# A language-model tower on one core: preparation of the scan's and the feed-forward block's weights moved to earlier stages

### Which function is being tuned?

```python
h = h + attention(layernorm(h))                  # 8 heads
x = layernorm(h)
# feed-forward block with a router: 6 experts of 341 rows, weighted per sequence
probs = softmax(x.mean(axis=1) @ router_w.T)     # (64, 11)
w = top2(probs) @ partition_table                # (64, 6)
g = gelu(einsum('bsd,edf->ebsf', x, W1) + b1)
h = h + einsum('be,ebsd->bsd', w, einsum('ebsf,efd->ebsd', g, W2) + b2)
x = layernorm(h)
# state-space block ("scan"): two spectral bands (paths k), 16 states
dt = softplus(dt_proj); a = -exp(a_log)
hd = x @ input_proj                              # 128 -> 1024
decay = exp(a * mean(dt) * t)
Bt = einsum('kbld,dn->kbln', bands(hd) * dt, b_proj)
y = einsum('kbln,dn->kbld', causal_conv(Bt, decay), c_proj)
h = h + (einsum('k,kbld->bld', path_w, y) + hd * skip_proj) @ output_proj
h = h + attention_and_experts(h)                 # as before, not touched
```

### What was edited?

1. The feed-forward weights are loaded into `H2` once its token numbers have been used, and split on GpSimd in the last seven steps of attention. The zeroing of the padding becomes two small DMAs.
2. The scan's raw weights are loaded into the end of `H2` during attention. Softplus, rates, decays, the folded matrices and their operands are worked out in the router's stretch, between the groups, on ScalarE, VectorE and TensorE; the last copies and masks follow on VectorE in the first two groups of the feed-forward loop.
3. The first four up products come ahead of the router's last matmuls, whose results go to other PSUM banks (C and D in place of A and B).
4. The inverse roots of the layer norm before the scan are worked out on GpSimd in the feed-forward loop, two groups later, in place of ScalarE's copies of the statistics and one pass over all sequences at the scan's start.

Room for the moved tensors is found by laying out the arena anew (left out here). `peeled` is how many groups are written out ahead of the loop.

```diff
 sp:
-            sp.wait_ge(f_zeroed, 1)
+            sp.wait_ge(oh_ready, 2 * CHUNKS)
+            sp.dma_start(f1[:, 15, FFN_ROWS - 15 * P:P], empty[:, 0:16 * P - FFN_ROWS]).then_inc(ffn_in, 16)
...
+            sp.wait_ge(oh_ready, nb)
             sp.dma_start(ip_raw, io["L1_attn_input_proj"].rearrange("d (c p) -> d c p", p=P)).then_inc(late_in, 16)
...
-            sp.wait_ge(phase_done[1], 4)
 pool, attention step:
+                if isinstance(j, int) and nb - 5 <= j < nb - 1:
+                    part_of_weights(j - (nb - 5))
+                if isinstance(j, int) and j >= nb - 1:
+                    last_weights(j - (nb - 1))
+            def part_of_weights(k):
+                c = slice(4 * k, 4 * k + 4)
...
+                pool.tensor_copy(f2_hi[:, c], f2[:, c])
+                pool.drain()
+                pool.tensor_tensor(f2_lo[:, c], f2[:, c], f2_hi[:, c].bitcast(F32), ALU.subtract)
+            def last_weights(k):
+                if k == 0:
+                    pool.wait_ge(gw_done, 2 * nb)
+                    pool.tensor_copy(f1_hi, f1)
+                    pool.drain()
+                if k == 1:
+                    pool.wait_ge(xw_done, 2 * nb)
+                    pool.tensor_tensor(f1_lo, f1, f1_hi.bitcast(F32), ALU.subtract)
+                    pool.drain().then_inc(w_split, 1)
 pool, phase 1:
-            for w, hi in ((f1, f1_hi), (f2, f2_hi)):
-                pool.tensor_copy(hi, w)
...
+                    if c == 2 and ongroup(g - 2):
+                        b = at(4 * g - 8, 4)
+                        wait(pool, mvs_ready, g - 1, own=True)
+                        pool.tensor_scalar(ve4, mv4[:, :, 1], LN_EPS, None, ALU.add)
+                        pool.drain()
+                        pool.tensor_tensor(rstd[:, b], ve4, neg_half[:].broadcast_to([P, 4]), ALU.pow)
+                        pool.drain()
+                        pool.tensor_tensor(mrstd[:, b], mv4[:, :, 0], rstd[:, b], ALU.mult).then_inc(mv_kept, 1)
 dve:
+                if isinstance(g, int) and g == 3:
+                    step_sizes(dve)
+                if isinstance(g, int) and g == 5:
+                    decay_rate(dve)
-            run_groups(dve, to_columns, groups + 2, peeled=4)
+            run_groups(dve, to_columns, groups + 2, peeled=6)
...
+            def scan_weights(g, c):
+                if g == 0 and c == 3:
+                    dve.tensor_copy(state_w, D[:, P:2 * P + STATES])
...
+                if g == 0 and c == 7:
+                    dve.tensor_tensor(back8, D[:, 3 * P:4 * P].unsqueeze(1).broadcast_to([P, 8, P]), ...)
+                if g == 1 and c in (2, 5, 7, 11):
...
+                    dve.tensor_tensor(d4, d4, const("causal").unsqueeze(1).broadcast_to([P, 4, P]), ALU.mult)
 dve, phase 2:
-            state_space_weights(dve)
-            dve.wait_ge(c_factors, 1)
+            dve.wait_ge(mv_kept, groups)
 act, phase 1:
+            act.activation(soft1, soft0, ACT.Exp, scale=-1.0)
+            act.activation(rate, a_log, ACT.Exp)
+            act.drain()
+            act.activation(soft1, soft1, ACT.Ln, bias=1.0)
+            act.drain().then_inc(c_act, 1)
+            act.preload_act_table(ACT.Exp)
 ... (columns_out)
+                if 4 * g + 4 > nb - 18:
+                    act.wait_ge(c_pe, 4)
                 act.activation(group_rows(H2, g), A[par][:]..., ACT.Copy).then_inc(xt_evac, 1)
+                if g in (1, 2):
+                    act.wait_ge(c_pe, 1)
+                    act.activation(half(ipT, g - 1), C[g - 1][:], ACT.Copy)
+                if g in (2, 3):
+                    for c in range(4 * g - 8, 4 * g - 4):
+                        last = act.activation(ops[:, c, 0:P], op_raw[:, c, :], ACT.Copy, scale=skip_col[:, c:c + 1])
...
+                if g == 4:
+                    act.activation(cproj8..., cproj.unsqueeze(2).broadcast_to([P, HDC, 8, STATES]), ACT.Copy).then_inc(c_act, 1)
+                if 7 <= g < 15:
...
+                    for n in (2 * g - 14, 2 * g - 13):
+                        last = act.activation(decays[:, n, :], const("age"), ACT.Exp, scale=rate[:, n:n + 1])
-                    if c == 15 and ongroup(g - 1):
-                        wait(act, mvs_ready, g, own=True)
-                        act.activation(mv_all[:, at(4 * g - 4, 4), :], mv4, ACT.Copy).then_inc(mv_kept, 1)
 pe, phase 1:
+            pe.wait_ge(late_in, 9 * 16)
+            for c in range(HDC):
+                last = pe.transpose(C[c // 4][:, (c % 4) * P:(c % 4) * P + P], ip_raw[:, c, :], ident)
+            def columns(g, par):
+                turn(g, par, xn, xn_ready, xt_evac, tb_done)
+                if g == 4:
+                    pe.wait_ge(c_dve, 2)
+                    pe.matmul(B[1][:, 0:1], const("ones"), dt_sum, start=True, stop=True).then_inc(c_pe, 1)
+                if 5 <= g < 8:
+                    pe.wait_ge(c_act, 2)
+                    for c in range(3 * g - 15, min(3 * g - 12, HDC)):
+                        last = pe.matmul(D[:, P:2 * P + STATES], ipT[:, c, :], ops[:, c, :], ...)
...
+                if 8 <= g < 11:
+                    pe.wait_ge(c_act, 3)
+                    for c in range(3 * g - 24, min(3 * g - 21, HDC)):
+                        last = pe.matmul(D[:, 3 * P:4 * P], cproj8[:, c, :], op_raw[:, c, :], ...)
...
+            pe.wait_ge(w_split, 1)
+            pe.wait_ge(c_dve, 3)
+            for c in range(4):
+                up(0, c, 0)
             pe.wait_ge(rt_dve, 3)
```

More of the change, by code:

```diff
@@ L203, in build @@
         (wk_hi, wk_lo), (wp_hi, wp_lo) = ((part(2048 * k, HEADS, P), part(2048 * k + 1024, HEADS, P)) for k in range(2))
-        xs_hi, xs_lo, gs_hi, gs_lo = (part(4096 + P * k, P) for k in range(4))
+        xs_hi, xs_lo, gs_hi, gs_lo = (part(13824 + P * k, P) for k in range(4))
         raw = [gws, xws, prob]
@@ L220, in build @@
         path_w, dt_sum, soft0, soft1 = piece(2), piece(1), piece(HDC), piece(HDC)
-        rate = piece(STATES)
+        rate, ve4 = piece(STATES), piece(4)
         mv4 = piece(8).rearrange("p (b k) -> p b k", k=2)
-        mv_all = sb("mv_all", [P, nb, 2])
         st4 = piece(24).rearrange("p (b k) -> p b k", k=6)
@@ L259, in build @@
         weighed, lo_even, lo_odd = sem("weighed"), sem("lo_even"), sem("lo_odd")
-        f_zeroed = sem("f_zeroed")
         ot_ready, ott_done, ffn_added, mvs_ready, mv_kept = (
@@ L265, in build @@
             sem("cxn_ready"), sem("ct_done"), sem("cxt_evac"), sem("cz_done"), sem("cz_evac"), sem("c_added"))
-        c_pe, c_dve, c_act, c_factors = sem("c_pe"), sem("c_dve"), sem("c_act"), sem("c_factors")
+        c_pe, c_dve, c_act = sem("c_pe"), sem("c_dve"), sem("c_act")
         (d_mv1, d_rs1, d_n2, d_qkv, d_qv, d_km, d_rinv, d_pv, d_ctx, d_x2, d_mv3, d_rs3, d_hadd) = (
@@ L336, in build @@
         pl = room(6 * PARTS * PARTS)
[L337 to L345, removed]
+        f1, f2 = H2[:, 0:CHUNKS, :], H2[:, CHUNKS:2 * CHUNKS, :]
+        ip_raw, op_raw = H2[:, nb - 18:nb - 10, :], H2[:, nb - 10:nb - 2, :]
+        bproj, cproj = (H2[:, nb - k, :].rearrange("p (h n) -> p h n", n=STATES) for k in (2, 1))
+        assert used[0] <= 4608
         used[0] = 0
@@ L350, in build @@
         zs, zm = room(STATES, nb), room(STATES, nb)
-        used[0] = 4096
-        ipT = room(HDC, P)
-        ops = room(HDC, P + STATES)
+        used[0] = 4608
+        cproj8 = room(HDC, P)
+        used[0] = 6272
         state_w, mixer, back8 = room(P + STATES), room(P), room(8, P)
+        decays, ipT, ops = room(STATES, P), room(HDC, P), room(HDC, P + STATES)
+        raw_end = 11920
         hb = ipT.rearrange("p h d -> p (h d)")[:, 0:STATES * nb].rearrange("p (b n) -> p b n", n=STATES)
         hT = arena[:, 0:1024].rearrange("p (q l) -> p q l", l=P)
-        cproj8 = arena[:, 2048:3072].rearrange("p (h d) -> p h d", d=P)
         used[0] = raw_end
@@ L491, in _ @@
                          empty.unsqueeze(1).broadcast_to([P, tiles, P + 1])).then_inc(emptied, 16)
-            sp.wait_ge(f_zeroed, 1)
+            sp.wait_ge(oh_ready, 2 * CHUNKS)
+            sp.dma_start(f1[:, 15, FFN_ROWS - 15 * P:P], empty[:, 0:16 * P - FFN_ROWS]).then_inc(ffn_in, 16)
+            sp.dma_start(f2[FFN_ROWS - 15 * P:P, 15, :], empty[FFN_ROWS - 15 * P:P, 0:P]).then_inc(ffn_in, 16)
             sp.dma_start(f1.rearrange("p c d -> p (c d)")[:, 0:FFN_ROWS].rearrange("p (e f) -> p e f", e=FFN_E),
@@ L586, in step @@
                     pool.tensor_tensor(mrstd[:, at(j - 2)], mv3[:, 0:1], rstd[:, at(j - 2)], ALU.mult).then_inc(rs3_ready, 1)
+                if isinstance(j, int) and nb - 5 <= j < nb - 1:
[5 more added lines that the diff above has]
+                if k == 0:
+                    pool.wait_ge(ffn_in, 96)
+                pool.tensor_copy(f2_hi[:, c], f2[:, c])
+                pool.drain()
+                pool.tensor_tensor(f2_lo[:, c], f2[:, c], f2_hi[:, c].bitcast(F32), ALU.subtract)
+            def last_weights(k):
+                if k == 0:
```

(125 more changed lines are left out.)

### Where does the old version spend its time?

One profiled execution on the slowest core, in us unless ns is written; L12 is line 12 of the kernel. 1 busy time (PEld: TensorE's weight loads), 2 busy tenths in 40 slices (PEclk: granted clock), 3 DMA queues, 4 the chain that ended last, 5 costly groups with the idle time before them and its releaser, 6 DMA issues.

```text
span 1869.1 us, 43025 instructions
## 1 busy us (share of the span) xinstructions
PE 1602.6 (86%) x10623; PEld 1336.8 (72%) x10624; DVE 1289.2 (69%) x3678; ACT 1151.5 (62%) x3810; POOL 943.0 (50%) x1725
## 2 busy tenths in 40 slices
PE   4999999999999849999999986699999984018887
PEld 2999999999999737767777756477777763017776
DVE  6888888888888686776777766478888856004443
ACT  1666666666666526777777763089999970105554
POOL 2455555555555324444444441147777760755555
PEclk8999999999999959999999998889999995559999
DMA  7800000000000020000000000000000002113330
GB/s 221 88 0 0 0 0 0 0 0 0 0 0 0 2 70 1 1 0 0 0 0 0 0 7 0 0 8 12 17 11 14 15 18 90 48 29 48 49 45 17
DMA packets 53840, 37.90 MB, mean 20 GB/s; under 512 B 10496, under 2 KB 49564, under 8 KB 53556
## 3 DMA queue, kind: packets, MB, share of 16 engines
q1 hardware_dynamic: 41508, 30.99, 7.4%
q0 software_dynamic: 12272, 6.22, 2.5%
HBM read 22.00 MB, written 17.86 MB: 21 GB/s over the span
## 4 chain that ended last, share of the span: by engine, by line
PE 64%; DVE 10%; issue 8%; DVEq 6%; ACT 4%; POOL 3%; POOLq 2%; DMA 1%; SPq 1%; ACTq 0%
PE bank L287 20%; PE bank L1753 6%; PE bank L1558 6%; PE bank L1582 6%; PE bank L1550 6%; PE bank L1773 3%; PE bank L1590 3%; ACT bank L1404 3%; DVE parts L1160 3%; POOL sorted_x L703 2%; PE bank L1765 2%; DVEq L1327 2%; PE bank L1759 1%; DVEq L1332 1%; DVE arena L1144 1%
## 5 line engine op out<-in xcount | busy, mean ns | idle before, releaser
L287 PE MATMUL bank<-parts 128*128 128x512 f32 x2304 | 597.0, 404 | 15.6 <-DVE parts L1160 3.9
L287 PEld LDWEIGHTS bank<-parts 128*128 128x128 f32 x2304 | 415.8, 189 | 141.9 <-DVE parts L1160 60.9
L621 POOL TENSOR_TENSOR parts<-arena,parts 128x512 fp32r<-128x512 f32 x128 | 164.9, 1289 | 223.4 <-ACT parts L1397 223.4
L1404 ACT ACTIVATE bank<-bank,vecT 128x512 f32<-128x512 f32 x256 | 169.5, 662 | 108.9 <-PE bank L287 106.6
L1365 ACT ACTIVATE arena<-bank,small 128x128 f32<-128x128 f32 x512 | 180.3, 378 | 81.1 <-DVE small L1079 81.1
L1464 ACT ACTIVATE arena<-bank,small 128x128 f32<-128x128 f32 x512 | 180.0, 386 | 1.3 <-DVE small L1271 1.3
L715 POOL DMA_INDIRECT out<-arena x71 | 110.2, 1552 | 84.4 <-DVE arena L1343 80.5
L1171 DVE TENSOR_TENSOR bank<-bank,arena 128x512 f32<-128x512 f32 x128 | 89.3, 697 | 83.5 <-ACT bank L1404 83.5
L1372 ACT ACTIVATE arena<-bank 128x512 f32<-128x512 f32 x128 | 76.5, 598 | 111.6 <-PE bank L287 106.7
L1517 ACT ACTIVATE arena<-bank,arena 128x128 f32<-128x128 f32 x284 | 81.2, 369 | 86.1 <-PE bank L1810 86.1
L1753 PE MATMUL bank<-arena 64*128 64x256 f32 x512 | 130.0, 407 | 1.2 <-ACT arena L1464 1.0
(11 more groups left out here) (370 smaller groups left out, 3573.5 us busy)
## 6 DMA issues: line engine op xcount, KB each, us to landing
sorted_x<-empty SPq DMA_DIRECT2D x1, 4579.5 KB, 53.2
arena<-sorted_x SPq DMA_DIRECT2D x71, 64.5 KB, 1.8
out<-big SPq DMA_DIRECT2D x16, 256.0 KB, 2.3
wide<-ids_rows SPq DMA_DIRECT2D x3, 896.0 KB, 11.3
big<-in_L_ffn_w SPq DMA_DIRECT2D x1, 2048.0 KB, 9.6
con<-in_constants SPq DMA_DIRECT2D x1, 1681.5 KB, 7.1
out<-arena POOLq DMA_INDIRECT x71
sorted_x<-wide,arena POOLq DMA_INDIRECT x64, 2.3
```

The costliest lines, as they stand in the source:

```text
L287: last = eng.matmul(dst, lhs[a], rhs[b], start=start and k == 0, stop=stop and k == 2)
L621: pool.tensor_tensor(hid_lo[:, c % 4], hid[:, (c // 2) % 2], hid_hi[:, c % 4].bitcast(F32), ALU.subtract).then_inc(lo_even, 1)
L1404: act.activation(ring[c % 4][:], ring[c % 4][:], ACT.Gelu, bias=fb1[:, c:c + 1]).then_inc(gelu_done, 1)
```

### How long did it take before?

| | before |
|---|---|
| median of the runs | 1873.6 us |
| the profiled execution's own time | 1870.92 us |
| its span in the trace | 1869.1 us |
| TensorE matmul busy | 1602.6 us (86%) |
| VectorE busy | 1289.2 us (69%) |
| ScalarE busy | 1151.5 us (62%) |
| GpSimd busy | 943.0 us (50%) |
| mean granted TensorE clock | 0.928 |

### What happened to the run time?

New time over old: 0.985, so faster.

The changed kernel takes 1844.8 us (two runs, 1843.51 and 1846.15) against 1873.6: a ratio of 0.985, 95% interval 0.9821 to 0.9878, or 28.8 us less. Against the 17 runs of the kernel before that were measured later, with the experiments (median 1871.2 us), it is 26.4 us less. The profiled execution took 1843.51 us, with a span of 1841.7.

The account below looks back on a forecast made before the run. The prediction took the chain of waits to bound the scan's start, VectorE the router's stretch and TensorE attention. Its terms, 20 + 9.8 - 6 + 3 - 3 - 1, gave 23 us less, 1850.6 us; range 1838 to 1863 us.

Parts of the forecast that it names:

- the emptied way into the scan: Between feed-forward block and scan: of 22.4 us without tiled work about 2 us stay, so some 20 us go.
- The hold-up of VectorE: Router's stretch: normalizations slowed while GpSimd splits the feed-forward weights; with the split in attention 9.8 us go.
- What attention pays: Attention: some 11 us of GpSimd splitting in seven steps can hold up VectorE; much fits in, 3 us lost.
- What the preparation costs in the router's stretch: Router's stretch: added matmuls at 1.2 GHz exceed the 1.6 us pitch; with table changes and VectorE steps, 6 us back.
- The early up products: Router's small steps: first four up products and activations run there, 4 us gone, 1 lost delaying the router's matmuls.
- The feed-forward loop: Feed-forward loop: the roots and masks fit into idle time, 1 us lost.
- the slower end: About 1880 us: roots delay low halves in 16 groups (19 us), split holds attention 11, preparation costs its 20 again.

### Why was the prediction right?

The prediction was 1850.6 us, 23 us less, mostly from the emptied way into the scan. It came out at 1844.8, 28.8 us less (ratio 0.985, interval 0.9821 to 0.9878). The direction, the main term and the range (1838 to 1863 us) were right. Two terms of the sum were mis-sized and cancelled, so that part of the match is luck.

**Main cause.** Most of the gain, 20.6 us, comes from the way into the scan. Between the feed-forward block and the scan, all tiled work used to wait for a serial chain: two table loads, small VectorE steps, and matmuls that depended on them. It is now done where engines had room. From the last transposes of the feed-forward block to the scan's first normalization, 25.0 us became 4.4: 20.6 us, against some 20 foreseen. With only this preparation put back, the kernel took 1865.9 us, ratio 0.9969 to the kernel before, 21 us more than the changed kernel, and the chain stood there again, the way taking 27.3 us.

**The hold-up of VectorE.** The prediction said that 9.8 us would go from the router's stretch when GpSimd splits the weights elsewhere: four normalizations take 1.10 us, but took 4.26 and 7.73 us beside that split. With the split alone moved into attention, the stretch went from 36.9 to 27.1 us: 9.8. The Trainium skill ("SBUF — State Buffer", section "Who interferes with whom") says that a VectorE operation such as `tensor_scalar` in a two-port mode and a GpSimd operation lock a shared pair of ports, and the loser waits for the whole instruction. The trace agrees: the two long groups fall on GpSimd's two casts (3.74 us) and two subtractions (7.58 us).

**What attention pays: the first mis-sized term.** 3 us were foreseen, by VectorE being held up over seven steps. The router's stretch starts 5.7 us later, and for the most part not for that reason: the last subtraction, 4.50 us long, stands in GpSimd's program ahead of the inverse root of the last sequence, which the whole stretch waits for. That root started 4.1 us after its statistics were ready. With this one instruction left out it started 0.1 us after them, and the stretch 3.8 us earlier. Of the rest, 0.5 us are two small VectorE steps of the scan's preparation, and 1.2 fell earlier in attention; whether VectorE was held up there is not shown. The step that failed was to count the split's work against attention's slack, without asking which GpSimd step comes last before the phase ends. The Trainium skill ("GPSIMD Engine Reference", section "Performance versus the Vector engine") gives 4497 ns for a two-input fp32 addition of 2048 elements. The subtraction of that size here agrees, at 4.50 us; in the kernel before, two of the same size took 7.58 together, 3.79 each.

**What the preparation costs in the router's stretch: the second mis-sized term.** 6 us were foreseen. By the prediction's figures, 2.7 of them come from TensorE: for three groups, transposes and a share of the first product would take 2.5 us at the low clock, 0.9 more than the 1.6 us at which VectorE starts one group after another. The others were the second product, ScalarE's two tables and small VectorE steps. With the preparation put back at the scan's start the stretch took 27.1 us against 29.7: it costs 2.5 us, and 0.5 more with the two VectorE steps ahead of the stretch. The step that failed was to let TensorE set the pace at the 0.50 (1.2 GHz) of an emptier stretch. The first such group did take 2.5 us (668.63 to 671.16), at a granted clock of 0.50. But then the clock was 0.92 from 672 to 676 us and 1.00 from 676 to 682, and four transposes took 0.63 us in place of 1.09. Over the stretch the mean was 0.73; without the preparation it stayed at 0.50. So VectorE, at about 1.6 us a group, went on setting the pace. It stood idle for 0.56 us at the first of these groups, and that is the most that TensorE can have cost in place of 2.7. The rest of the 2.5 us is VectorE's own small steps (some 1.4 us) and a wait of 0.43 us for ScalarE behind its table loads.

**The early up products.** 3 us net were foreseen: 4 gained, 1 lost by delaying the router. With these products put behind the router again, the way from the stretch's last sum to the first transposes of the loop took 52.6 us against 50.1: they are worth 2.5 us. The loss did not come: the router's matmuls started 0.6 us later but took 6.42 us in place of 7.08. In the kernel before, the same way took 51.8 us, so only 1.8 us of the 2.5 show in the whole change; where the other 0.7 goes is open.

**The feed-forward loop.** 1 us was foreseen for roots and masks. From its first to its last transposes the loop took 371.2 us before and 371.8 after, and 371.1 with the roots but with the scan's masks and weights back at the scan's start. The roots cost nothing that shows, and the slower end that the prediction named for them, 19 us, did not come.

**The rest.** Up to the scan's first normalization the traces differ by 23.3 us, the 23 that was foreseen; but this is a sum of misses: the router's stretch started 2.7 us later than foreseen and the early up products brought 1.2 less, while the preparation cost 3.5 less inside the stretch and the loop 0.4 less. Another 1.0 us comes until the last scatter on the chain of waits. From there to the end, in the untouched expert stage, pass 216.1 us in the trace of the kernel before and 213.0 to 213.6 in the five others, among them the one with only the split moved. These 3.1 us are not put down to the change: one trace of before is no sample, and runs of the kernel before spread over 8 us. Whether some part of them is real stays open. The last 1.4 us of the 28.8 lie between the medians and the two executions that were traced.

### What carries over to other kernels?

A serial preparation between two tiled stages can be worth most of its length on the chain when it moves into a stage with idle engines, even if hardly any engine's busy time falls: here 20.6 of 25.0 us, for some 3 us in the stage that took it in. When work moves to an engine that runs in order, ask which later, short instruction of that engine the next stage waits for: a 4.5 us operation ahead of a 0.6 us root cost 3.8 us here. And when matmuls are added to a half-idle stretch, ask which clock they will bring about, and do not price all of them at the one seen before.

### What did the runs show of the hardware?

With more matmuls in TensorE's gaps its clock was higher, which paid for a part of them: in the router's stretch its matmuls were busy 19.9 of 30 us at a mean clock of 0.73 with the preparation, and 17.9 of 28 us at 0.50 without it. All three traces with the preparation in that stretch have 0.67 to 0.73 there, all three without it 0.50. And the same subtraction on GpSimd took 4.50 us at attention's end and 3.79 on average in the router's stretch before; the cause stays open.
